# Attention with two heads stacked in the two row halves of the TensorE array

## What was changed

Each stack now holds two heads, the even one from row 0 and the odd one from row 64, with three slots of 16 rows (the low x low product is left out) and two rows for the maxima. A matmul names 48 or 50 rows of one half. A head is now addressed by half and by pair; the stacks have half the columns. The items (now "cells") go through the heads in the order 0, 1, 2, 3, so that neighbours in that order lie in different halves. Code for one maximum instruction over two PSUM banks is there, but is switched off (`WIDE = False`), so each takes one bank. The plan weighs a cell by its columns plus 144 for each different width. A quarter of the stacks is loaded by 12 transfers where it was 8.

```diff
-KMAX = P - 2
-KSCORE = P
+HALF = P // 2
+PAIRS_G = G // 2
+KMAX = 3 * HD
+KSCORE = KMAX + 2
+Q_STACK, K_STACK = (0, 0, 1), (0, 1, 0)
+WIDE = False
...
-        for h in range(0, G, 2):
-            for head in (h, h + 1):
-                items.append(("chunk", j, j, [(head, 3, 0, 4 * P)]))
-                items.append(("chunk", j, j, [(head, 2, 0, 3 * P), (head, 0, 3 * P, P)]))
-            pair = [(h, 1, 0, 2 * P), (h + 1, 1, 2 * P, 2 * P)]
+        cells += [("chunk", j, j, [(h, 3, 0, 4 * P)]) for h in range(G)]
+        cells += [("chunk", j, j, [(h, 2, 0, 3 * P), (h, 0, 3 * P, P)]) for h in range(G)]
+        for h in range(2):
+            pair = [(h, 1, 0, 2 * P), (h + 2, 1, 2 * P, 2 * P)]
...
-        q_st = [sb(f"q{k}", [KSCORE, G, S], F32R) for k in range(2)]
-        k_st = [sb(f"k{k}", [KSCORE, G, S], F32R) for k in range(2)]
+        q_st = [sb(f"q{k}", [P, PAIRS_G, S], F32R) for k in range(2)]
+        k_st = [sb(f"k{k}", [P, PAIRS_G, S], F32R) for k in range(2)]
...
-                for h in (2 * half, 2 * half + 1):
-                    ins = pe.matmul(ps_s[half][:, h % 2, first:], k_st[k][:, h, kb * P:(kb + 1) * P],
-                                    q_st[k][:, h, j * TILE + first:(j + 1) * TILE], start=True, stop=True)
+                for a in range(2):
+                    stack = slice(a * HALF, a * HALF + KSCORE)
+                    ins = pe.matmul(ps_s[half][:, a, first:], k_st[k][stack, half, kb * P:(kb + 1) * P],
+                                    q_st[k][stack, half, j * TILE + first:(j + 1) * TILE], start=True, stop=True)
...
-                    query = (j * BLOCKS + i) * P
-                    ins = pe.matmul(ps_m[y % BANKS][:, first:first + width], q_st[k][0:KMAX, h, query:query + P],
-                                    k_st[k][0:KMAX, h, c * TILE:c * TILE + width], start=True, stop=c < j)
+                    query, stack = (j * BLOCKS + i) * P, slice(h % 2 * HALF, h % 2 * HALF + KMAX)
+                    ins = pe.matmul(bank[:, first:first + width], q_st[k][stack, h // 2, query:query + P],
+                                    k_st[k][stack, h // 2, c * TILE:c * TILE + width], start=True, stop=c < j)
```

More of the change, by code:

```diff
@@ L378, with max_cells @@
 BANKS = 3
-KMAX = P - 2
-KSCORE = P
-def max_items():
-    items = []
+WIDE = False
+def max_cells():
+    cells = []
     for j in reversed(range(TILES_B)):
-        for h in range(0, G, 2):
-            for head in (h, h + 1):
-                items.append(("chunk", j, j, [(head, 3, 0, 4 * P)]))
-                items.append(("chunk", j, j, [(head, 2, 0, 3 * P), (head, 0, 3 * P, P)]))
-            pair = [(h, 1, 0, 2 * P), (h + 1, 1, 2 * P, 2 * P)]
-            items += [("chunk", j, j, [x]) for x in pair] if (j, h) == (0, 0) else [("chunk", j, j, pair)]
+        cells += [("chunk", j, j, [(h, 3, 0, 4 * P)]) for h in range(G)]
+        cells += [("chunk", j, j, [(h, 2, 0, 3 * P), (h, 0, 3 * P, P)]) for h in range(G)]
+        for h in range(2):
+            pair = [(h, 1, 0, 2 * P), (h + 2, 1, 2 * P, 2 * P)]
+            cells += [("chunk", j, j, [x]) for x in pair] if (j, h) == (0, 1) else [("chunk", j, j, pair)]
@@ L396, in max_items @@
         for c in reversed(range(j)):
-            items += [("chunk", j, c, [(h, i, 0, TILE)]) for i in range(BLOCKS) for h in range(G)]
+            cells += [("chunk", j, c, [(h, i, 0, TILE)]) for i in range(BLOCKS) for h in range(G)]
     for j in range(TILES_B):
[L399 to L407, removed]
@@ L408, with widths, max_ops @@
-LAST_CHUNK = {max(y for y, x in enumerate(ITEMS) if x[0] == "chunk" and x[1] == j): j for j in range(TILES_B)}
-assert NI % BANKS == 0
+        last = max(y for y, x in enumerate(cells) if x[0] == "chunk" and x[1] == j)
+        cells.insert(min(last + 1 + LATER, len(cells)), ("rows", j))
+    return cells
+CELLS = max_cells()
+NI = len(CELLS)
+assert NI % BANKS == 0
+def widths(y):
+    return [x[3] for x in CELLS[y][3]]
+def max_ops():
+    ops, y = [], 0
+    while y < NI:
+        two = WIDE and y % BANKS % 2 == 0 and y % BANKS + 1 < BANKS and CELLS[y][0] == "chunk"
+        two = two and CELLS[y][:3] == CELLS[y + 1][:3] and widths(y) == widths(y + 1)
+        ops.append((y, y + 1) if two else (y,))
+        y += len(ops[-1])
+    return ops
@@ L410, with cell_plan @@
+LAST_CHUNK = {max(y for y, x in enumerate(CELLS) if x[0] == "chunk" and x[1] == j): j for j in range(TILES_B)}
+OPS = max_ops()
+NOPS = len(OPS)
+EARLY = next(op[-1] + 1 for op in OPS if op[0] >= CELLS.index(("rows", TILES_B - 1)) + EXTRA)
+READ = [o + 1 for o, cells in enumerate(OPS) for _ in cells]
 RECIPROCALS = 20
-def item_plan():
-    items = [(0, y) for y in range(EARLY, NI)] + [(1, y) for y in range(EARLY)]
+def cell_plan():
+    cells = [(0, y) for y in range(EARLY, NI)] + [(1, y) for y in range(EARLY)]
+    share = {y: len(op) for op in OPS for y in op}
@@ L419, in vector_time @@
     def vector_time(y):
-        return 900 if ITEMS[y][0] == "rows" else TILE + 120
+        if CELLS[y][0] == "rows":
+            return 900
+        return sum(x[3] for x in CELLS[y][3]) + 144 * len(set(widths(y))) / share[y]
     pieces = [TILE - first + P for _, _, first in UNITS for _ in range(3)]
-    whole, plan, at, done, spent = sum(vector_time(y) for _, y in items), [], 0, 0, 0
+    whole, plan, at, done, spent = sum(vector_time(y) for _, y in cells), [], 0, 0, 0
     for w in pieces:
@@ L426, in item_plan @@
         piece = []
[L427 to L430, removed]
+        while done < len(cells) and spent <= whole * at / sum(pieces):
+            for _ in range(share[cells[done][1]]):
+                piece.append(cells[done])
+                spent += vector_time(cells[done][1])
+                done += 1
         plan.append(piece)
-    assert done == len(items)
+    assert done == len(cells)
     return plan
@@ L505, in attend @@
         ident16 = sb("ident16", [P, P], BF16)
-        part = sb("part", [P, TILES_B, G, BLOCKS, TILES_B])
+        part = sb("part", [P, TILES_B, BLOCKS * G, TILES_B])
         row_max = sb("row_max", [P, G, BLOCKS])
@@ L513, in attend @@
         ps_s = [ctx.enter_context(nc.psum_tensor(f"at_pss{m}", [P, 2, TILE], F32)) for m in range(2)]
-        ps_m = [ctx.enter_context(nc.psum_tensor(f"at_psm{m}", [P, TILE], F32)) for m in range(BANKS)]
+        ps_m = ctx.enter_context(nc.psum_tensor("at_psm", [P, BANKS, TILE], F32))
         ps_o = ctx.enter_context(nc.psum_tensor("at_pso", [P, TILE], F32))
@@ L519, in attend @@
         pool_made = sem("pool_made")
-        DVE_MADE, EVEN_MADE, ALL_MADE = 4, 3, 5
+        DVE_MADE, MASK_MADE, POOL_MADE = 5, 2, 4
         landed = [[sem(f"landed{k}{c}") for c in range(TILES_B)] for k in range(2)]
@@ L537, in attend @@
         block = ctx.enter_context(nc.Block())
-        QUARTER = 8 * 16
+        QUARTER = 2 * (len(Q_STACK) + len(K_STACK)) * 16
         MAX_STEPS = 4
@@ L545, in load_quarter @@
             rows = bass.ds(n * (G * HD), G * HD)
[L546 to L549, removed]
+            for stack, parts, slots in ((q_st[k], (q_hi, q_lo), Q_STACK), (k_st[k], (k_hi, k_lo), K_STACK)):
+                for a in range(2):
+                    for slot, part_n in enumerate(slots):
+                        first = a * HALF + slot * HD
+                        sp.dma_start(stack[first:first + HD, :, cols].bitcast(F32),
+                                     parts[part_n][rows, cols].rearrange("(p a r) n -> a r p n", a=2, r=HD)[a]).then_inc(landed[k][c], 16)
         def load_v(sp, n, k):
@@ L561, in store_maxima @@
                 nth = n * TILES_B + (TILES_B - 1 - j)
-                done = n * NI + (ITEMS.index(("rows", j)) + 1)
+                done = n * NOPS + READ[CELLS.index(("rows", j))]
                 wait_apart(sp, item_done, done, passed_sp)
@@ L566, in store_maxima @@
                 wait_apart(sp, rows_saved, nth * 16 + 16 * (TILES_B + 1), passed_sp)
-                sp.dma_start(q_st[k][KMAX:KSCORE, :, j * TILE:(j + 1) * TILE].bitcast(F32),
-                             m_all[rows, :].rearrange("(a h i) n -> a h (i n)", a=2, h=G)).then_inc(rows_landed[j], 16)
+                for a in range(2):
+                    sp.dma_start(q_st[k][a * HALF + KMAX:a * HALF + KSCORE, :, j * TILE:(j + 1) * TILE].bitcast(F32),
+                                 m_all[rows, :].rearrange("(l p a i) n -> a l p (i n)", l=2, a=2, i=BLOCKS)[a]).then_inc(rows_landed[j], 16)
             def next_quarter(n, k, c):
@@ L622, in group @@
                     load_v(sp, n + 2, k)
+            sp.wait_ge(init, DVE_MADE)
             for n in range(2):
+                if n == 1:
+                    sp.wait_ge(pool_made, POOL_MADE)
                 for c in reversed(range(TILES_B)):
@@ L627, in _ @@
                 load_v(sp, n, n)
-            sp.wait_ge(init, DVE_MADE)
-            sp.wait_ge(pool_made, ALL_MADE)
             store_maxima(0, 0, 3)
@@ L650, in _ @@
             pool.wait_ge(pool_made, 2)
[L651 to L656, removed]
```

(83 more changed lines are left out.)

## The computation

```python
H, hd = (NUM_HEADS, HEAD_DIM)            # 16, 16
q = (x @ wq + bq).reshape(B, S, H, hd).transpose(0, 2, 1, 3)
...
scores = jnp.einsum('bhqd,bhkd->bhqk', q, k) / jnp.sqrt(jnp.float32(hd))
scores = jnp.where(causal[None, None, :, :], scores, neg)
attn = jax.nn.softmax(scores, axis=-1)
out = jnp.einsum('bhqk,bhkd->bhqd', attn, v)
```

## Baseline

| what | value |
|---|---|
| time, median of 3 runs | 3528.35 us (3518.43, 3528.35, 3529.47) |
| span of the profiled execution | 3529.3 us, beside the run of 3529.47 us |
| mean granted TensorE clock | 0.966 of full speed |
| TensorE matmul busy | 3294.7 us, 93% |
| VectorE busy | 2595.7 us, 74% |
| ScalarE busy | 1502.1 us, 43% |
| GpSimd busy | 507.1 us, 14% |
| matmuls for the maxima (x2560) | 956.5 us busy |
| matmuls for the scores (x2560) | 768.4 us busy |
| matmuls with V (x5120) | 608.0 us busy |
| row maxima of one width on VectorE (x1936) | 1242.5 us busy |

### Profiler output for the unedited kernel

How to read it: one execution, slowest core, us unless ns; L and a number is a source line. 1 busy time by engine, 2 the same in 40 slices (tenths; PEclk the granted TensorE clock), 3 DMA queues, 4 the chain that set the end, 5 groups by cost and what they waited for, 6 DMA issues and landing times. The chain is left out here.

```text
span 3529.3 us, 60870 instructions
## 1 busy us (share of the span) xinstructions
PE 3294.7 (93%) x19008; PEld 2223.8 (63%) x19008; DVE 2595.7 (74%) x5407; ACT 1502.1 (43%) x1911; POOL 507.1 (14%) x485
## 2 busy tenths in 40 slices
PE   6868999999999999999999999869999999999999
PEld 5644554554555555555555555458888888888888
DVE  7866776776777767777777777277777777777776
ACT  2312555555555555555555565622322222222221
POOL 5660100000010100000001000142111111111110
PEclk9976999999999999999999999989999999999999
DMA  5895322313322331331232231120000010010100
GB/s 188 290 242 78 52 45 49 61 30 56 55 42 43 54 66 33 55 55 35 51 55 44 47 50 40 36 72 25 25 31 26 28 40 25 25 31 25 38 12 13
DMA packets 190208, 200.26 MB, mean 57 GB/s; under 512 B 27952, under 2 KB 127664, under 8 KB 189872
## 3 DMA queue, kind: packets, MB, share of 16 engines
q1 hardware_dynamic: 189872, 196.06, 25.2%
HBM read 126.76 MB, written 69.21 MB: 56 GB/s over the span
## 5 line engine op out<-in xcount | busy, mean ns | idle before, releaser
L729 DVE TENSOR_REDUCE at_part<-at_psm 128x1 f32<-128x512 f32 (+2 forms) x1936 | 1242.5, 682 | 416.9 <-PE at_psm L784 295.3
L673 ACT ACTIVATE at_probs<-at_pss 128x1024 f32<-128x1024 f32 (+3 forms) x1280 | 1100.8, 896 | 915.5 <-PE at_pss L766 912.4
L784 PE MATMUL at_psm<-at_k,at_q 126*128 126x512 f32 (+3 forms) x2560 | 956.5, 421 | 35.2 <-DMA at_k<-k_lo 25.9
L766 PE MATMUL at_pss<-at_q,at_k 128*128 128x512 f32 (+3 forms) x2560 | 768.4, 386 | 74.4 <-DMA at_q<-m_all 50.9
L784 PEld LDWEIGHTS at_psm<-at_k,at_q 126*128 126x128 f32 x2560 | 486.2, 197 | 538.4 <-DVE at_part L729 385.6
L804 PE MATMUL at_pso<-at_probs,at_v 128*32 128x512 f32 (+3 forms) x5120 | 608.0, 547 | 0.1
L766 PEld LDWEIGHTS at_pss<-at_q,at_k 128*128 128x128 f32 x2560 | 459.7, 195 | 177.7 <-issue 67.8
L1031 ACT ACTIVATE fe_silu<-fe_psg 128x512 f32<-128x512 f32 x256 | 153.1, 598 | 896.2 <-PE fe_psu L1254 895.9
L664 POOL TENSOR_SCALAR_AFFINE_SELECT at_probs<-at_probs 128x512 f32<-128x512 f32 x256 | 163.2, 637 | 1857.7 <-ACT at_probs L673 1857.7
L1254 PE MATMUL fe_psg<-fe_x2s,fe_w_ex 128*128 128x512 f32 x1536 | 406.3, 399 | 20.9 <-DVE fe_h_f L1141 11.5
L1254 PE MATMUL fe_psu<-fe_x2s,fe_w_ex 128*128 128x512 f32 x1536 | 402.3, 396 | 0.0
(11 more groups left out here) (118 smaller groups left out, 1782.0 us busy)
## 6 DMA issues: line engine op xcount, KB each, us to landing
v_all<-pr_v SPq DMA_DIRECT2D x64, 256.0 KB, 4.2
at_q<-q_hi SPq DMA_DIRECT2D x128, 128.0 KB, 3.8
at_q<-q_lo SPq DMA_DIRECT2D x128, 128.0 KB, 4.9
at_k<-k_hi SPq DMA_DIRECT2D x128, 128.0 KB, 5.8
at_k<-k_lo SPq DMA_DIRECT2D x128, 128.0 KB, 6.2
at_v<-v_all SPq DMA_DIRECT2D x64, 256.0 KB, 3.9
pr_x<-in_L_attn_x_dram SPq DMA_DIRECT2D x16, 512.0 KB, 4.3
q_hi<-pr_qk_h SPq DMA_DIRECT2D x16, 512.0 KB, 2.8
```

The costliest lines, as they stand in the source:

```text
L673: act.activation(probs[u % RING][:, 2 * half:2 * half + 2, first:], ps_s[half][:, :, first:], ACT.Exp, scale=HD ** -0.5).then_inc(exp_read ...
L729: dve.tensor_reduce(part[:, j, h:h + len(segments), i, c], ps_m[y % BANKS][:, first:first + len(segments) * width].rearrange("p (a n) -> p ...
L766: ins = pe.matmul(ps_s[half][:, h % 2, first:], k_st[k][:, h, kb * P:(kb + 1) * P], q_st[k][:, h, j * TILE + first:(j + 1) * TILE], start= ...
L784: ins = pe.matmul(ps_m[y % BANKS][:, first:first + width], q_st[k][0:KMAX, h, query:query + P], k_st[k][0:KMAX, h, c * TILE:c * TILE + wid ...
```

## Measured

The edit cost 4.0% of the run time.

| | before | after |
|---|---|---|
| time, median of 4 runs each | 3528.11 us | 3668.61 us (3649.87 to 3684.79) |
| ratio to before | 1 | 1.0403, 95% interval 1.0360 to 1.0447 |
| span of the profiled execution | 3529.3 us | 3648.0 us |
| mean granted TensorE clock | 0.966 | 0.895 |
| matmul busy | 3294.7 us, 93% | 3425.2 us, 94% |

The change made the kernel 4.0% slower. Three views of the profile after show where the time went. First stretches (window, length, busy time and instructions of PE, PEld, DVE, ACT, POOL; then the granted clock, DMA share, GB/s): one of 600 us, as in the earlier trace rows, and two neighbours within one group of heads.

A forecast was written before the change was run, and what follows sets the result against it. VectorE's 2.48 us per unit was to bound attention: 325 us gained there, about 50 us given back for the maxima's DRAM trip, the rest unchanged, so 3,528.11 us becomes about 3,255 us, range 3,120 to 3,450 us.

The forecast's parts named there:

- Side by side: Attention's neighbouring matmuls in different row halves run together; two scores fall from 0.63 to roughly 0.40 us, about 0.46 us per unit.
- VectorE's share: VectorE's busy part of attention: 0.90 instead of 0.75, so attention lasts about 1,625 us instead of some 1,950 us.
- one unit stood for all: In attention, one unit of about 3.07 us was the basis: TensorE then needs 2.2 to 2.6 us, VectorE 2.48 us.
- strongest way to the other side: Lower TensorE clock in attention: at 0.6 throughout, about 3.6 us per unit, end near 3,850 us; chance of slower 0.16.
- The trip of the maxima: Maxima's way through DRAM in attention: less work to hide behind, 3 us lost in each of 16 groups, about 50 us.

## Looking back

### Why the prediction was wrong

**The measured outcome.** The kernel became 140 us slower (3668.61 against 3528.11 us) although matmuls in different row halves do run side by side, because two costs outweigh that gain: changes of height at the diagonal blocks (neighbouring matmuls that name different numbers of rows), and a lower clock. The first: a 128-row mask matmul stands behind every 48-row matmul of a diagonal block, the next matmul starts 0.16 us after a mask instead of 0.04 us, and two maxima with their masks, behind scores, take 0.85 us where they took 0.41 us. Keeping the masks within the 64 rows of the head's half, alone, brought the kernel from 3668.61 to 3432.31 us, below the 3524.05 us of before (a test: it leaves half of the queries unmasked when their maxima are taken). Putting the same change of height into the old kernel, alone, cost 149 us, 0.146 us for each of 1,024 masks, with the clock unmoved at 0.99. The 236 us are more than this price, since keeping the masks in the half also lets the matmuls of the other half run beside a masked cell, and the time at the half clock fell from 612 to 501 us. The Trainium skill says on its page "TensorEngine Tiling (Array Packing)", under Tiling Modes, that changing the tiling mode, and not just the tile, drains TensorE. The trace agrees, with 0.16 us from a mask's start to the next matmul instead of 0.04 us; the page names no price.

The second cost is the clock. In attention 612 us ran at 1.2 GHz, against 78 us before. In such a stretch two products with V follow each other like this, with four maxima and four scores between them and no mask:

```profile
1195.02 1.93 PE L824 MATMUL at_pso<-at_probs,at_v 128*32 128x512 f32 x8
...
1199.18 1.93 PE L824 MATMUL at_pso<-at_probs,at_v 128*32 128x512 f32 x8
```

That unit takes 4.16 us; at the full clock the median of 120 such units is 2.70 us. So each microsecond at the half clock loses about 0.35 us, and the 534 us more lose some 190 us. What the runs show to lower the clock is the number of rows that the half-height matmuls name: with the masks kept in the half, naming 62 and 64 rows instead of 48 and 50, the new ones zeros, lifted the clock from 0.86 to 0.95 in the stretch from 600 to 1,200 us, cut the time at the half clock from 501 to 177 us, and took the kernel from 3432.31 to 3343.82 us. The rows that each matmul names are not the whole of it: naming 64 instead of 126 rows in the old kernel's matmuls for the maxima brought the mean clock of the whole kernel down to 0.85 and the time to 4451.97 us, although its scores still named 128 rows; the kernel after, which names fewer, had 0.88 to 0.90. There nothing runs side by side, and the height changes at every maximum; which of the two counts was not separated. As an estimate from these numbers, 140 us of loss are some 190 us of clock and 150 to 200 us of changes of height (149 us in the old kernel, or the 236 us less what 111 us fewer at the half clock are worth), less a gain of some 200 to 250 us.

**Side by side: right, and its gain oversized.** The prediction had neighbouring matmuls in different row halves run together and a unit fall from 3.07 us to the 2.48 us of VectorE's four reductions, a gain of 325 us. A matmul for a maximum and one for a score do start at the same instant, but the unit takes 2.70 us at the full clock. The gain comes to some 200 to 250 us by the estimate above. VectorE's share, which the prediction put at 0.90, reached 0.81 (488.23 of 600 us) even in the fastest kernel tried, the one with the masks in the half and the rows of zeros, which was 179 us faster than the kernel before.

**The step that failed: one unit stood for all.** "TensorE then needs 2.2 to 2.6 us per unit, and VectorE's 2.48 us becomes the bound" was read from a unit without a diagonal cell and carried over 1,950 us of attention. The 1,024 full-height masks between half-height matmuls were never priced, that is, put at nothing without a reason; by the estimate above their changes of height cost 150 to 200 us. VectorE's share came to 403.41 of 600 us, 0.67, since TensorE set the pace all the same. The trace of the kernel before held a hint of the price: there a maximum or a score starts 0.04 us after a mask, but a product with V, which names 32 columns instead of 128, starts 0.16 us after it.

```profile
1208.20 0.23 PE L787 MATMUL at_psm<-at_mask,at_ident 128*128 128x128 bf16 x1
1208.36 1.06 PE L804 MATMUL at_pso<-at_probs,at_v 128*32 128x512 f32 x8
```

**The clock: named, and undersized in its weight.** The prediction gave a lower clock as the strongest way to the other side and named the use of half the rows, but held that a part of it "would eat the gain without turning it round". A part came, 0.82 between 600 and 1,200 us instead of the 0.6 it reckoned with, and its some 190 us ate most of the gain; the changes of height on top turned it round. The other half of its reason, that TensorE waits for VectorE, is not what the runs show: the clock rose to 0.95 in the kernel in which TensorE was busy least (551.59 of 600 us) and VectorE most (488.23 us).

**The trip of the maxima, wrong.** The prediction gave back some 50 us because the maxima's trip through DRAM would have less work to hide behind. The wait fell from 25.5 us to 0.2 us between 600 and 1,800 us, where TensorE took longer and there was more work. In the fastest kernel tried the wait was 31 us from 300 to 2,300 us, still under the 65 us of the kernel before; why it did not grow even there was not tested (the load is also split in two).

**What stays open.** The new order of the cells and the new weights of the plan were not undone by themselves. The zero rows were not tried without the mask's change, so how much of the clock they alone would give back is not known. No run masks all queries with matmuls of half height, so the 3432.31 and 3343.82 us are times of tests and not of a finished kernel. One more matmul of 48 rows in each diagonal cell lowered the clock between 600 and 1,200 us from 0.82 to 0.78, and one of 128 rows to 0.75: the taller one also adds changes of height among half-height matmuls. What part such changes have in the clock, there and in the old kernel with 64-row maxima, was not separated.

### What to carry to other kernels

When a matmul is cut to half of the array's rows, look at every other matmul in the same stretch of the program, the small ones too: here, taking 1,024 short masks from full height to half height brought back 236 us and turned a loss into a gain. Keep all of them at one height, or, which was not tried here, group them so that the height seldom changes. Then read the granted clock by stretch before and after, since a stretch can look 98% busy at half the speed; rows of zeros that fill up the half left a unit at the full clock at 2.70 us and held the clock up here.

### What the runs showed of the hardware

- Rows of zeros are not idle weight: with 62 and 64 instead of 48 and 50 rows named, the added ones zeros against ones, the mean clock of 600 us went from 0.86 to 0.95, and the kernel became 88 us faster, 3432.31 to 3343.82 us.
- With mask matmuls of 64 instead of 128 rows among matmuls of 126 and 128 rows, the next matmul started 0.16 us after a mask instead of 0.04 us, and the kernel took 0.146 us more for each mask; the clock stayed at 0.99.
- The busy share does not tell the clock's level: TensorE was busy 42.30 of 43 us at 2.4 GHz from 1,394 to 1,437 us and 26.46 of 27 us at 1.2 GHz from 1,438 to 1,465 us.
